# Routed expert tiles taken in pairs, with a shared transpose and down products in 64-row halves

## What was changed

Tiles go in pairs (q is a pair, w the tile in it, r the pair's place in a turn of four). The gated product is written in three pieces: 128 columns of each tile, and one piece with the last 48 columns of both, padded to 64 each, which a third transpose turns at once. The last down product of the first tile uses rows 0 to 63 of the array, that of the second rows 64 to 127; the second one's weights are copied by VectorE from a doubled `wdn1` into a buffer of its own. The loads, the copies, the taking out of weights and indices and the waits go by pairs; VectorE takes them out for pair q+2 in turn q, between the two gated products.

```diff
--- before.py
+++ after.py
+HALF = P // 2
+PAIRS = MOE_TILES // 2
...
+        wends = [xq[:, 0, :], xq[:, 1, :], xr[:, 0, :], xr[:, 1, :]]
-        hT = sb("n1_rem_or_hT", [P, 2, D])
+        hT = prx[:, 13 * D:16 * D].rearrange("p (u t) -> p u t", u=2)
+        hp = hh[:, :, :].rearrange("p u d -> p (u d)")
+        hp2 = hp[:, 2 * P:3 * P].rearrange("p (w f) -> p w f", w=2)
...
-        XB, GB, HB, YB = 0, 2, 4, 6
+        XB, HB, GB, YB = 0, 1, 2, 4
...
-            def load_rows(i, r):
-
-                if not isinstance(i, int) or i >= 4:
-                    sp.wait_ge(sig["x_tr"], i - 3)
-                    sp.wait_ge(sig["wj_ready"], i - 3)
-                    sp.wait_ge(sig["ixa_ready"], i - 3)
-                row_at = nc.values_load(rtab[0:1, bass.ds(i, 1)], engines=(mybir.EngineType.SP,), min_val=0,
-                                        max_val=(NEXP - 1) * REGION + CAP,
-                                        skip_runtime_bounds_check_because="a region's start and a minimum with its size")
-                sp.dma_start(xg[:, r % 4, :], xe_d.rearrange("e p c -> (e p) c")[bass.ds(row_at, P), 0:XCOLS]
-                             ).then_inc(g_in[r % 4], 16)
+            def load_pair(q, r):
+
+                if not isinstance(q, int) or q >= 2:
+                    sp.wait_ge(sig["x_tr"], q - 1)
+                    sp.wait_ge(sig["wj_ready"], 2 * q - 2)
+                    sp.wait_ge(sig["ixa_ready"], 2 * q - 2)
+                for w in range(2):
+                    t = 2 * (r % 2) + w
+                    row_at = nc.values_load(rtab[0:1, bass.ds(2 * q + w, 1)], engines=(mybir.EngineType.SP,), min_val=0,
+                                            max_val=(NEXP - 1) * REGION + CAP,
+                                            skip_runtime_bounds_check_because="a region's start and a minimum with its size")
+                    sp.dma_start(xg[:, t, :], xe_d.rearrange("e p c -> (e p) c")[bass.ds(row_at, P), 0:XCOLS]
+                                 ).then_inc(g_in[t], 16)
...
-            def tile(i, m, r):
-                n1_, n2_ = later(i, m, r, 1), later(i, m, r, 2)
+
+            def result(q, m, r):
+
+                act.wait_ge(sig["dn"], q + 1)
+                for w in range(2):
+                    t = 2 * (r % 2) + w
+                    act.wait_ge(sig["wj_ready"], 2 * q + w + 1)
+                    if not isinstance(q, int) or q >= 2:
+                        act.wait_ge(y_st[t], 32 * m + 16 * (r // 2))
+                    else:
+                        act.wait_ge(ys_st[t], 32 if t < 2 else 16)
+                    a.activation(yy[:, t, :], ps[:, YB + t, 0:D], ACT.Copy,
+                                 scale=wj[:, 2 * r + w:2 * r + w + 1]).then_inc(sig["y_ready"], 1)
+
+            def turn(q, m, r):
+
+                act.wait_ge(sig["h_tr"], q + 1)
+                if not isinstance(q, int) or q >= 2:
+                    act.wait_ge(sig["dn"], q - 1)
+                a.activation(hT[:, r % 2, :], ps[:, HB, 0:3 * P], ACT.Copy).then_inc(sig["hT_ready"], 1)
+
+            def pair(q, m, r):
+                n1_, n2_ = later(q, m, r, 1), later(q, m, r, 2)
                 if n1_:
                     turn(*n1_)
                 if n2_:
-                    silu(*n2_)
-                result(i, m, r)
-            silu(1, 0, 1)
+                    silu(n2_[0], 0)
+                    silu(n2_[0], 1)
+                result(q, m, r)
...
-            def h_transpose(i, m, r):
-                w = r % 2
-                pe.wait_ge(sig["h_ready"], i + 1)
-                for c in range(2):
-                    last = t.transpose(ps[:, HB + w, c * P:(c + 1) * P], hh[:, w, c * P:(c + 1) * P], idf[:, :])
+            def h_transposes(q, m, r):
+
+                for j in range(3):
+                    last = t.transpose(ps[:, HB, j * P:(j + 1) * P], hp[:, j * P:(j + 1) * P], idf[:, :])
                 last.then_inc(sig["h_tr"], 1)
 
-
-
-            def down(i, m, r, e):
-
-                w = r % 2
-                t.matmul(ps[:, YB + w, 0:D], hT[:, w, 0:P],
-                         wdn0_s[:, bass.ds(e, 1), :].rearrange("p a f -> p (a f)"), start=True, stop=False)
-                t.matmul(ps[:, YB + w, 0:D], hT[:, w, P:2 * P],
-                         wdn1_s[:, bass.ds(e, 1), :].rearrange("p a f -> p (a f)"), start=False, stop=True).then_inc(sig["dn"], 1)
+            def down(q, m, r, e):
+
+                for w in range(2):
+                    t.matmul(ps[:, YB + 2 * (r % 2) + w, 0:D], hT[:, r % 2, w * P:(w + 1) * P],
+                             wdn0_s[:, bass.ds(e[w], 1), :].rearrange("p a f -> p (a f)"), start=True, stop=False)
+                t.matmul(ps[:, YB + 2 * (r % 2), 0:D], hT[0:HALF, r % 2, 2 * P:3 * P],
+                         wdn1_s[0:HALF, bass.ds(e[0], 1), :].rearrange("p a f -> p (a f)"), start=False, stop=True)
+                t.matmul(ps[:, YB + 2 * (r % 2) + 1, 0:D], hT[HALF:P, r % 2, 2 * P:3 * P], wends[r][HALF:P, :],
+                         start=False, stop=True).then_inc(sig["dn"], 1)
 
             expert = {}
 
-            def tile(i, m, r):
-                n1_, n2_, n3_ = [later(i, m, r, k) for k in (1, 2, 3)]
+            def pair(q, m, r):
+                n1_, n2_, n3_ = [later(q, m, r, k) for k in (1, 2, 3)]
                 if r == 0:
-                    expert[0], expert[1] = expert_of(i), expert_of(n1_[0])
+                    expert[0], expert[1] = experts_of(q), experts_of(n1_[0])
                 if n2_:
-                    expert[2] = expert_of(n2_[0])
+                    expert[2] = experts_of(n2_[0])
                     pe.wait_ge(sig["xT_ready"], n2_[0] + 1)
-                pe.wait_ge(sig["hT_ready"], i + 1)
+                pe.wait_ge(sig["hT_ready"], q + 1)
+                pe.wait_ge(sig["wd_ready"], q + 1)
                 if n3_:
                     rows_in(*n3_)
-                    x_transpose(*n3_)
                 if n1_:
-                    h_transpose(*n1_)
+                    pe.wait_ge(sig["h_ready"], 3 * n1_[0] + 3)
+                    h_transposes(*n1_)
+                if n3_:
+                    x_transposes(*n3_)
                 if n2_:
                     gate_up(*n2_, expert[2])
-                down(i, m, r, expert[0])
+                down(q, m, r, expert[0])
                 expert[0], expert[1] = expert[1], expert.get(2)
...
-            def x_copy(i, m, r):
-                w = r % 2
-                dve.wait_ge(sig["x_tr"], i + 1)
-                if not isinstance(i, int) or i >= 2:
-                    dve.wait_ge(sig["gu"], i - 1)
-                v.tensor_copy(xT[:, w, :], ps[:, XB, 0:D]).then_inc(sig["xT_ready"], 1)
-
-            def take_rows(i, m, r):
-
-                e = nc.values_load(etab[0:1, bass.ds(i, 1)], engines=(mybir.EngineType.DVE,), min_val=0, max_val=NEXP - 1,
-                                   skip_runtime_bounds_check_because="a sum of 31 comparisons")
-                if not isinstance(i, int) or i >= 4:
-                    dve.wait_ge(sig["y_ready"], i - 3)
-                v.tensor_copy(wj[:, r % 4:r % 4 + 1], xg[:, r % 4, bass.ds(WCOL + e, 1)]).then_inc(sig["wj_ready"], 1)
-                if not isinstance(i, int) or i >= 8:
-                    dve.wait_ge(y_st[r % 4], 32 * m + 16 * (r // 4) - 16)
-                v.tensor_tensor(ixa[:, r:r + 1], xg[:, r % 4, ICOL:ICOL + 1].bitcast(U32), gone[:, bass.ds(i, 1)],
-                                ALU.bitwise_or).then_inc(sig["ixa_ready"], 1)
+            def x_copy(q, m, r):
+
+                dve.wait_ge(sig["x_tr"], q + 1)
+                if not isinstance(q, int) or q >= 2:
+                    dve.wait_ge(sig["gu"], 2 * q - 2)
+                v.tensor_copy(xT[:, r % 2, :], ps[:, XB, :]).then_inc(sig["xT_ready"], 1)
+
+            def take_rows(q, m, r):
+
+                for w in range(2):
+                    t, j = 2 * (r % 2) + w, 2 * r + w
+                    e = nc.values_load(etab[0:1, bass.ds(2 * q + w, 1)], engines=(mybir.EngineType.DVE,), min_val=0,
+                                       max_val=NEXP - 1, skip_runtime_bounds_check_because="a sum of 31 comparisons")
+                    if not isinstance(q, int) or q >= 4:
+                        dve.wait_ge(sig["y_ready"], 2 * q + w - 7)
+                    v.tensor_copy(wj[:, j:j + 1], xg[:, t, bass.ds(WCOL + e, 1)]).then_inc(sig["wj_ready"], 1)
+                    if not isinstance(q, int) or q >= 4:
+                        dve.wait_ge(y_st[t], 32 * m + 16 * (r // 2) - 16)
+                    v.tensor_tensor(ixa[:, j:j + 1], xg[:, t, ICOL:ICOL + 1].bitcast(U32), gone[:, bass.ds(2 * q + w, 1)],
+                                    ALU.bitwise_or).then_inc(sig["ixa_ready"], 1)
+                if not isinstance(q, int) or q >= 4:
+                    dve.wait_ge(sig["dn"], q - 3)
+                v.tensor_copy(wends[r][HALF:P, :], wdn1_s[HALF:P, bass.ds(e, 1), :].rearrange("p a f -> p (a f)")
```

(166 more changed lines are left out.)

## The computation

```python
xe = zeros((E, C, D)).at[flat_idx, safe_pos].add(x_rep)      # E = 32, D = 256
g = einsum('ecd,edf->ecf', xe, w_gate)                       # F = 176
u = einsum('ecd,edf->ecf', xe, w_up)
ye = einsum('ecf,efd->ecd', silu(g) * u, w_down)
y_tok = ye[flat_idx, safe_pos] * vmask
y = sum(y_tok.reshape(T, TOP_K, D) * topk_w[..., None], axis=1)
return y + shared_expert(x2d)
```

## Where the time went without the edit

| | before |
|---|---|
| time, median of 3 runs | 642.33 us (642.15 to 648.52) |
| the profiled execution: its own time, its span | 644.07 us, 642.2 us |
| TensorE busy, whole span | 577.5 us, 90% |
| VectorE, ScalarE, GpSimd busy | 330.2, 342.6, 371.9 us |
| 400 to 500 us of the span: TensorE, VectorE, ScalarE, GpSimd busy | 99.20, 42.03, 44.54, 61.56 us |
| granted TensorE clock there | 1.00 |
| routed stage in the chain of waits | from about 296 to 620 us |

### One profiled run, no edit

The page is one execution under the profiler, slowest core; times in us unless marked ns, Lnnn a source line. Parts: engine busy times, 40 slices in busy tenths (PEclk is TensorE's granted clock), DMA queues, the critical chain, the costliest instruction groups (busy, mean ns, idle before and its releaser), DMA issues.

```text
span 642.2 us, 15606 instructions
## 1 busy us (share of the span) xinstructions
PE 577.5 (90%) x3719; PEld 404.7 (63%) x3720; DVE 330.2 (51%) x1148; ACT 342.6 (53%) x770; POOL 371.9 (58%) x490
## 2 busy tenths in 40 slices
PE   3789999999998688699999999999999999999960
PEld 2436666666665343587777777777777777777740
DVE  4667777777777545363344434444444444434410
ACT  4687777777777566213444444444444444444430
POOL 6225766666667726550566656666566656656662
PEclk9999999999999959889999999999999999999995
DMA  3445656666666628433656566666566556563206
GB/s 108 128 135 173 214 207 207 212 210 214 208 220 228 230 83 269 170 126 99 103 101 112 99 103 107 105 104 106 102 105 107 99 97 112 101 106 77 62 2 131
DMA packets 76906, 88.03 MB, mean 137 GB/s; under 512 B 19280, under 2 KB 67152, under 8 KB 76624
## 3 DMA queue, kind: packets, MB, share of 16 engines
q1 hardware_dynamic: 53520, 57.27, 30.2%
q0 software_dynamic: 23360, 30.46, 25.1%
HBM read 47.81 MB, written 46.14 MB: 146 GB/s over the span
## 4 chain that ended last, share of the span: by engine, by line
PE 82%; ACT 4%; DMA 3%; DVE 3%; issue 3%; POOL 2%; SPq 0%; POOLq 0%; DVEq 0%; ACTq 0%
PE ps L717 24%; PE ps L795 9%; PE ps L793 9%; PE ps L740 7%; PE ps L705 5%; PE ps L785 5%; PE ps L949 4%; PE ps L749 3%; PE ps L869 3%; PE ps L695 3%; PE ps L829 3%; PE ps L864 2%; PE ps L836 2%; ACT pr_or_xT_sg L572 2%; PE ps L913 1%
## 5 line engine op out<-in xcount | busy, mean ns | idle before, releaser
L717 PE MATMUL ps<-wgu_s,pr_or_xT_sg 128*128 x512 | 172.7, 460 | 0.0
L487 POOL DMA_INDIRECT out<-qT_or_xg_yy,ixa x64 | 99.5, 1554 | 80.1 <-issue 31.9
L487 POOL DMA_INDIRECT acc<-qT_or_xg_yy,ixa x64 | 99.4, 1553 | 63.0 <-ACT qT_or_xg_yy L661 24.3
L1035 DVE TENSOR_TENSOR at_n2T_or_h<-pr_or_xT_sg,ps 128x176 f32<-128x176 f32 x128 | 43.2, 338 | 145.8 <-ACT pr_or_xT_sg L553 145.8
L717 PEld LDWEIGHTS ps<-wgu_s,pr_or_xT_sg 128*128 128x128 f32 x512 | 87.3, 190 | 27.0
L1116 DVE TENSOR_REDUCE nm<-ps 128x4 f32<-128x512 f32 x128 | 87.3, 685 | 33.1 <-PE ps L829 32.6
L661 ACT ACTIVATE qT_or_xg_yy<-ps,wj 128x256 f32<-128x256 f32 x128 | 60.8, 475 | 70.9 <-PE ps L795 70.9
L553 ACT ACTIVATE pr_or_xT_sg<-ps 128x176 f32<-128x176 f32 x128 | 40.7, 318 | 102.8 <-PE ps L717 102.8
L572 ACT ACTIVATE pr_or_xT_sg<-ps 128x512 f32<-128x512 f32 x128 | 74.9, 597 | 33.9 <-PE ps L869 33.0
L793 PE MATMUL ps<-wdn_s,n_rem_or_hT 128*128 x256 | 76.1, 379 | 0.0
L795 PE MATMUL ps<-wdn_s,n_rem_or_hT 128*128 x256 | 76.1, 379 | 0.0
(11 more groups left out here) (158 smaller groups left out, 876.9 us busy)
## 6 DMA issues: line engine op xcount, KB each, us to landing
qT_or_xg_yy<-slot_rows SPq DMA_DIRECT2D x128, 146.0 KB
wgu_s<-wgu SPq DMA_DIRECT2D x16, 704.0 KB
wdn_s<-wdn SPq DMA_DIRECT2D x32, 256.0 KB
slot_rows<-ones SPq DMA_DIRECT2D x32, 128.0 KB
xq<-x SPq DMA_DIRECT2D x16, 128.0 KB, 3.5
xr<-x SPq DMA_DIRECT2D x16, 128.0 KB, 2.1
out<-x SPq DMA_DIRECT2D x16, 128.0 KB, 1.7
n_transposed<-at_n2T_or_h SPq DMA_DIRECT2D x16, 128.0 KB
```

The lines of the kernel that those rows point to most:

```text
L487: g.indirect_dma_start(acc_d[r % 2], bass.IndirectOffsetOnAxis(ap=ixa[:, r:r + 1], axis=0), yy[:, r % 4, :], None, bounds_check=T - 1, oob ...
L717: last = t.matmul(ps[:, GB + w, 0:GU], x[:, c * P:(c + 1) * P], wgu_s[:, bass.ds(e, 1), c, :].rearrange("p a f -> p (a f)"), start=(c == 0 ...
```

## Measured

The changed kernel takes 911.43 us (median of 4 runs, 902.97 to 915.77), the kernel before, run beside it, 645.42 us (median of 4). The ratio is 1.410, with a 95% interval of 1.394 to 1.425. The change makes the kernel some 266 us slower.

A forecast was written before the change was run, and what follows sets the result against it. Row loads were to bound the routed stage: 3.34 us to the taking out, 3.6 to 3.9 for loads, 0.77 for transposes, 7.7 to 8.0 a pair against 4.98, adding 169 to 187 us; 825 us, range 765 to 895.

The forecast's parts named there:

- the row loads lost their lookahead: Row loads in the routed stage: four buffers hold two pairs, so pair q+4's loads wait for pair q+2's taking out.
- a ring through the load: Routed stage: products, taking out, row load and transposes wait on each other in a circle, 7.7 to 8.0 us a pair.
- The ring at full clock: Routed stage without a lowered clock: 7.7 to 8.0 us a pair against 4.98, 169 to 187 us over some 62 pairs.
- from the start of the gate and up products to the end of the taking out: First term of the sum: 2.71 us for one tile, 0.63 more for the second, 3.34 us.
- SyncE and the landing: Second term: SyncE's work of about 1.0 us on each load, the last landing some 1.9 behind issue, 3.6 to 3.9 us.
- the seven transposes: Last term, on TensorE: the transposes that close the circle of waits, 0.77 us a pair.
- the lowered clock: TensorE, if gaps halved the granted clock: transposes and first products add 2.0 us a turn, time near 945 us.
- TensorE's savings would vanish in the idle time: Routed stage: what TensorE saves, and the added 64-row weight copy, would not show in the total.
- one transpose less and two products side by side: TensorE, each pair: one transpose removed and last down products perhaps overlapping, 0.54 us less of 4.98.
- 608 us if the loads came in time: Strongest way to the other side: 64 pairs save 0.54 us each; chance of faster by over 1% 0.05.

## Afterwards

### Why the prediction was right in its mechanism and wrong in its size

**The main cause of the outcome: the row loads lost their lookahead.** Lookahead is here the time between the release of a row buffer and the moment at which TensorE needs its new rows. The prediction said that four buffers hold only two pairs, that VectorE takes a pair's weights and indices out only one turn before the next load into its buffers is needed, and that this closes a ring through the load, for which TensorE waits in every turn. That was right. TensorE's 203.0 us of waiting for row loads stand in the trace, and with eight row buffers in place of four the kernel took 662.12 us instead of 911.43. The kernel before, tile by tile, went from 643.49 to 716.69 us (a single execution) when only its loads were made to wait for the tile two before and not four before.

The halved number of units alone does not explain it: two pairs are as much of TensorE's time as four tiles, 9.96 us. But the kernel before takes out tile i+3 in turn i, and the changed one takes out pair q+2 in turn q, a whole turn later. So one turn of 4.98 us is left for a way of 8.3 us from one landing to the next. Four buffers with the taking out a turn earlier would leave two turns, 9.96 us, and the wait might be gone; that is an estimate, and no run has it.

**The ring at full clock: sized nearly right.** Forecast were 7.7 to 8.0 us a pair; the turns at full clock took 8.39 us on the mean. In one of 8.30 us the terms are: from the start of the gate and up products to the end of the taking out 3.42 us (forecast 3.34); SyncE and the landing 3.67 (forecast 3.6 to 3.9); the seven transposes 0.98 (forecast 0.77); and 0.23 us from the landing to TensorE's first transpose, which the sum left out. The 825 us stand for turns of 7.93 us, and 0.37 us more in 62 turns are 23 us of the miss.

**The step that failed: the lowered clock, priced as a side case.** The prediction took full clock in the likeliest case and kept half clock, 2.0 us more in every turn and 945 us in all, as an "if" beyond its range. The truth lay between. The turns took 9.28 us on the mean, 0.98 more than the one of 8.30 at full clock, and over 63 turns that is 62 us; most of the miss of 86 us from 825 to 911 is this. Of 60 turns 46 ran partly at 1.2 GHz, with a granted clock of 0.81 to 0.84. The trace shows what TensorE did before: ahead of two such turns (10.02 and 9.48 us) it had stood idle for 3.40 and 3.48 us, ahead of two at full clock (8.40 and 8.30 us) for 2.94 and 3.07. With 12 unread products a pair in the gap, the clock stayed at 1.00 and the time was 866.66 us, 45 us less; some 14 us that the unread products themselves cost, in every fourth turn, have to be added to what the clock was worth, which gives some 60 us again. So a range that held the time had to reach past 900: a gap that is forecast to recur in each turn should be priced at both clocks.

The Trainium skill, page "TensorE: Matmul & The Clock Gate", section "HAM oscillation — how this bites in real kernels", tells of a matmul kernel in which each wait for a transfer lets the clock fall, so that every burst starts slow. The trace agrees that the clock falls around such waits, but in 46 of 60 turns only, and not always ahead of the burst: in the turn of 10.02 us the first three transposes took 0.55 us, as at full clock (0.54), and only the gate and up products behind them took 2.36 us instead of 1.20.

**The claim that TensorE's savings would vanish in the idle time: right, and the saving itself was overrated.** With four buffers TensorE stood idle in every turn, so nothing that it saved could show. The prediction counted 0.54 us a pair for one transpose less and two products side by side, and 608 us if the loads came in time. With eight buffers, and with the taking out behind all gated pieces, TensorE set the pace, and a pair took 4.78 us against 4.98: 0.20 us saved. The halves do overlap, but 0.21 us is lost at the 64-row products (0.64 us, one alone of 128 rows takes 0.43) and 0.15 at the transposes behind them (0.48 against 0.33 where all products use 128 rows). With those products over all 128 rows (which gives another output, and is for the price alone) a pair took 4.86 us. So of the 0.20 us the transpose less brings 0.12 and the halves 0.08.

Page "TensorEngine Tiling (Array Packing)" of the Trainium skill, section "Key Properties", says that a change of tiling mode drains TensorE; the trace agrees, with 0.21 and 0.15 us at the two changes of each pair, where the next weight load starts only 0.07 and 0.08 us before the products ahead of it end, and 0.38 us before where all use 128 rows.

The whole kernel with eight buffers, the taking out last and the halves took 634.79 us: the stage itself was 20.1 us shorter (from 303.3 to 603.9 us, before from 298.5 to 619.2), but it began 4.8 us later in that profile, and the tail was 29.2 us instead of 23.0. Of the 20.1 us, 63 times 0.20 are 12.6; some 5 more are pauses in the kernel before, whose every eighth tile took 2.74 to 3.05 us and not 2.49. At the end GpSimd had a queue of adds, issued every 1.86 us.

**What the prediction did not see.** Behind the load's ring stood a second one: with the taking out between the gated pieces, a pair takes 5.26 us on the mean even when all rows are there in time, more than the 4.98 before; so with the loads in time the kernel took 662.12 us and not the 608 of the prediction. It hid as long as the load's ring was longer. With eight buffers the order of VectorE's work alone was worth 662.12 less 634.79, 27 us.

### What to carry to other kernels

When work units are merged, count the buffers in the new units, and look in which turn each is given free: four buffers are four tiles but two pairs, and a pair freed one turn later leaves one turn. Then walk from "the last reader frees the buffer" through the load's latency to the first user, and compare with the length of a turn; here the walk (8.3 us) was longer than the turn's own work (4.98 us), and the difference was paid in every turn. A wait that comes back each turn on TensorE should be priced twice, as the wait and as the lowered clock that may follow it. Side by side products in row halves should pay more where several stand together, which no run here tries: going to them and back cost 0.36 us a pair of the 0.43 that they save.

### What the runs showed of the hardware that was not expected

- The two 64-row fp32 products of 256 columns ran fully side by side, 0.64 us together, in different halves of the rows and into different PSUM banks. The first weight load of the halves came only when the 128-row products were nearly through (454.93 of 455.00 us), and so did that of the transposes behind them (455.56 of 455.64). Where all products used 128 rows, both came 0.38 us before that end.
- The clock moved within a few turns of like length: turns of 9.48 and 8.40 us followed each other at 0.82 and 1.00. Unread products in the gap held it at 1.00 with TensorE 89% busy.
- Row loads of 146 KB landed in 2.2 us in the median with the DMA engines busy a third of the time (the changed kernel), and in 2.3 to 2.4 us with them busy 0.53 to 0.65 of it (the kernels with eight buffers). In the ring a load's latency was close to a constant.
